# Selective scan on eight cores: the decays in two PSUM banks in place of four SBUF tiles

## The edit

The tile `da` is no longer allocated in SBUF. Its place is taken by two PSUM banks, 0 and 7, which no other instruction of this stage uses after the first projection has been copied out of bank 0. ScalarE's exponential now writes PSUM, VectorE's scan reads its first operand from PSUM, and ScalarE may be two steps ahead of the scan in place of four. Everything else stays.

```diff
--- before.py
+++ after.py
@@ -189,7 +189,7 @@
         bdt, na, dp = sb("bdt", [P, K2]), sb("na", [P, K2, NS]), sb("dp", [P, K2])
         xp, az, rz = sb("xp", [M, S]), sb("az", [P, K2, S]), sb("rz", [P, K2, S])
         dt, u = sb("dt", [P, K2, S]), sb("u", [P, K2, S])
-        da, dbx, h, hc = sb("da", [P, 4, S]), sb("dbx", [P, 4, S]), sb("h", [P, 2, S]), sb("hc", [P, 4, S])
+        dbx, h, hc = sb("dbx", [P, 4, S]), sb("h", [P, 2, S]), sb("hc", [P, 4, S])
         yd, wz, lz = sb("yd", [P, K2, S]), sb("wz", [P, K2, S]), sb("lz", [P, K2, S])
 
         rows, mid, rest, b_row = sb("rows", [3 * 2 * NS, S], BF16), sb("mid", [M, S], BF16), sb("rest", [M, S]), sb("b_row", [P, 3, S])
@@ -209,6 +209,7 @@
 
         arrive(nc, {**sig, **g["ln_sig"]}, sig["load"], pairs, rates)
         y_ps = [ps[1], ps[2]]
+        da = [ps[0], ps[7]]
         for b in range(B):
             with nc.Block() as block:
                 @block.tensor
@@ -302,9 +303,9 @@
                             row_of_b(n + 2)
                         if n == 0:
                             act.wait_ge(sig["dt"], k + 1)
-                        if i >= 4:
-                            act.wait_ge(sig["h"], i - 3)
-                        act.activation(da[:, i % 4, :], dt[:, k, :], ACT.Exp, scale=na[:, k, n:n + 1]).then_inc(sig["da"], 1)
+                        if i >= 2:
+                            act.wait_ge(sig["h"], i - 1)
+                        act.activation(da[i % 2][:], dt[:, k, :], ACT.Exp, scale=na[:, k, n:n + 1]).then_inc(sig["da"], 1)
                     for k in range(K2):
                         act.wait_ge(sig["turned"], k + 1)
                         act.activation(s_out[:, ds(b * CH, CH), k::2],
@@ -359,7 +360,7 @@
                         dve.wait_ge(sig["dbx"], i + 1)
                         if i >= 2:
                             dve.wait_ge(sig["hc"], i - 1)
-                        dve.tensor_tensor_scan(h[:, i % 2, :], da[:, i % 4, :], dbx[:, i % 4, :], 0.0, ALU.mult, ALU.add
+                        dve.tensor_tensor_scan(h[:, i % 2, :], da[i % 2][:], dbx[:, i % 4, :], 0.0, ALU.mult, ALU.add
                                                ).then_inc(sig["h"], 1)
                         if i >= 1:
                             read_out(i - 1)
```

## The computation

```python
dt = jax.nn.softplus(dt_x @ W_dt.T + b_dt)
A = -jnp.exp(A_log)
dA = jnp.exp(jnp.einsum('bld,dn->bldn', dt, A))
dBx = jnp.einsum('bld,bln,bld->bldn', dt, Bm, x)

def step(h, inp):
    dA_t, dBx_t, C_t = inp
    h = dA_t * h + dBx_t
    y_t = jnp.einsum('bdn,bn->bd', h, C_t)
    return (h, y_t)
...
y = ys.swapaxes(0, 1) + x * D
```

## Where the time went without the edit

| | |
|---|---|
| time, median of 3 runs | 1049.81 us (1046.0 to 1055.24) |
| profiled execution, its own time | 1052.98 us |
| span of its slowest core | 1051.3 us (the eight cores: 1036.3 to 1051.3 us) |
| VectorE busy over the span | 649.4 us (62%) |
| ScalarE busy | 470.1 us (45%) |
| GpSimd busy | 317.7 us (30%) |
| TensorE busy (matmul) | 825.1 us (78%) |
| the 32 scans on VectorE | 46.3 us, first start at 40.7 us, last at 108.2 us |

### Its profile

One profiled execution on the slowest core, in us unless ns is written; L12 is line 12 of the kernel. 1 busy time (PEld: TensorE's weight loads), 2 busy tenths in 40 slices (PEclk: granted clock), 3 DMA queues, 4 the chain that ended last, 5 costly groups with the idle time before them and its releaser, 6 DMA issues. The chain is left out here.

```text
span 1051.3 us, 13014 instructions; the slowest of 8 cores (1036.3 to 1051.3 us)
## 1 busy us (share of the span) xinstructions
PE 825.1 (78%) x4169; PEld 609.1 (58%) x4169; DVE 649.4 (62%) x1415; ACT 470.1 (45%) x960; POOL 317.7 (30%) x362
## 2 busy tenths in 40 slices
PE   2366794476788979889798897998576996689996
PEld 1121353254677557775577765797455885467775
DVE  3999445768784586855877658754424666246731
ACT  4344112474545655556555556533322333225542
POOL 1599000049985045750356603500010000000000
PEclk9599897678999999999999999999896998679998
DMA  5000003100300003000020020000098200200000
GB/s 150 0 1 1 0 1 86 41 1 21 101 22 1 21 1 101 21 1 21 1 93 30 1 74 14 2 1 2 10 373 222 80 1 0 91 1 1 1 2 10
DMA packets 17299, 42.03 MB, mean 40 GB/s; under 512 B 7376, under 2 KB 8688, under 8 KB 15184
## 3 DMA queue, kind: packets, MB, share of 16 engines
q1 hardware_dynamic: 15568, 30.86, 10.1%
q0 software_dynamic: 1664, 10.34, 3.0%
HBM read 36.67 MB, written 0.26 MB: 35 GB/s over the span
## 5 line engine op out<-in xcount | busy, mean ns | idle before, releaser
L1438 POOL TENSOR_SCALAR_AFFINE_SELECT dr_L<-dr_L 128x512 f32<-128x512 f32 x16 | 10.3, 648 | 266.7 <-DVE dr_L L1517 266.7
L980 PE MATMUL bank<-dr_W,dr_X 128*128 128x128 f32 x384 | 55.1, 288 | 31.2 <-DVE dr_W L1547 31.2
L980 PEld LDWEIGHTS bank<-dr_W,dr_X 128*128 128x128 f32 x384 | 49.2, 197 | 45.9 <-DVE dr_W L1547 43.1
L1499 DVE SCALAR_TENSOR_TENSOR dr_qkv<-bank,dr_cw,dr_qkv 128x511 f32<-128x511 f32 (+2 forms) x96 | 71.2, 747 | 7.5 <-ACT dr_qkv L1224 5.1
L329 POOL TENSOR_TENSOR ma_dbx<-ma_u,ma_b_row 128x512 f32<-128x512 f32 x32 | 67.1, 2133 | 13.9 <-DVE ma_u L346 13.9
L1296 ACT ACTIVATE dr_X<-bank 128x256 f32<-128x256 f32 x96 | 35.8, 382 | 77.2 <-PE bank L966 77.1
L230 PE MATMUL bank<-ma_hc,ident 128*128 128x512 f32 x64 | 40.8, 729 | 35.3 <-DVE ma_hc L355 35.3
L917 PE MATMUL bank<-xn_fm,dr_wq 128*128 128x512 f32 x128 | 61.9, 611 | 3.1 <-DVE dr_A L1530 3.1
L1465 POOL COPY dr_Lc<-dr_L 128x256 f32<-128x256 f32 x96 | 52.5, 600 | 8.6 <-PE bank L970 8.6
L479 PE MATMUL bank<-e_part,e_w 128*128 128x512 f32 (+1 forms) x200 | 53.3, 412 | 0.6 <-DVE shared L645 0.6
L362 DVE TENSOR_TENSOR_SCAN ma_h<-ma_da,ma_dbx 128x512 f32<-128x512 f32 x32 | 46.3, 1446 | 5.1 <-POOL ma_dbx L329 1.2
(11 more groups left out here) (370 smaller groups left out, 2279.8 us busy)
## 6 DMA issues: line engine op xcount, KB each, us to landing
e_w<-in_e_w POOLq DMA_DIRECT2D x4, 1328.0 KB, 15.7
dr_wq<-in_dr_wq SPq DMA_DIRECT2D x4, 1024.0 KB, 5.6
e_w<-in_e_w POOLq DMA_DIRECT2D x1, 2560.0 KB, 24.8
e_w<-in_e_w SPq DMA_DIRECT2D x1, 2048.0 KB, 10.1
dr_wg<-in_dr_wg SPq DMA_DIRECT2D x4, 512.0 KB, 7.1
dr_wo<-in_dr_wo SPq DMA_DIRECT2D x4, 512.0 KB, 4.1
mla_wo<-in_mla_wo SPq DMA_DIRECT2D x1, 2048.0 KB, 10.9
mla_wqn<-in_mla_wqn SPq DMA_DIRECT2D x1, 1536.0 KB, 9.3
```

Source lines behind the costliest of these rows:

```text
L980: last = pe.matmul(ps[WB[j]][:, HW + q * P:HW + (q + 1) * P], X[:, j, q, :], W[:, j, of_pair(q)], start=True, stop=True)
L1499: ins = dve.scalar_tensor_tensor(out=qkv[:, i, n:], in0=ps[TILE[i]][:, 0:S - n], scalar=cw[:, i, 3 - n:4 - n], in1=qkv[:, i, n:], op0=ALU. ...
```

## Expected

The prediction took VectorE to bound the stage: 29 steps times 0.20 us is 5.8 us, plus some 0.8 + 0.9 us at the start, together 7.5 us saved, giving 1042.5 us, range 1036 to 1050.

## Timing with the edit

The kernel now needs 0.62% less time.

| | before | after |
|---|---|---|
| time, median of 20 runs | 1052.78 us | 1045.88 us |
| ratio after / before | | 0.9938 (95% interval 0.9921 to 0.9955) |
| profiled execution, its own time | 1052.98 us | 1047.26 us |
| span of its slowest core | 1051.3 us | 1045.5 us |
| start of the first scan to start of the last | 67.55 us | 59.83 us |

The ratio is worth 6.5 us of 1052.78 (4.7 to 8.3 by the interval). The row on the scans takes the core with the longest span in each trace.

A forecast was written before the change was run, and what follows sets the result against it.

The forecast's parts named there:

- The competition ends when one operand of the scan is in PSUM: Scan loop: with decays in PSUM the scan falls to about 1.23 us, GpSimd's product toward 1.26 us.
- VectorE bounds the stage, and GpSimd only slows its scan: Scan loop: VectorE's scan (1.434 us), product with C (0.66 us) and a small gap set the 2.14 us step.
- The size: Scan loop: 29 steps times 0.20 us saved is 5.8 us; with the start, together 7.5 us.
- both readings: Old step: VectorE's chain sets it (the prediction's), or scan and GpSimd's product take turns and their sum sets it.
- The wrong reading: Old step: the prediction's view that VectorE's chain of scan and product sets it, GpSimd only slowing the scan to 1.43 us.
- The start gains 0.8 + 0.9 us: Second scan, which waited 1.16 us for GpSimd and ran 2.20 us: gains some 0.8 + 0.9 us with both products short.
- The shorter ring does not bite: ScalarE's decays, two tiles ahead: 0.71 us a decay, 0.60 us a row of B per two steps; about 0.7 us spare.
- The way to the slower side: Scan loop: contention stays, PSUM operand adds 0.06 us a scan (2 us), odd decays come late (5 us): 1057 us.
- Its third part: ScalarE's row of B makes each odd decay 0.3 us late, most easily while TensorE has half its clock: 5 us.

## Looking back

### Why the prediction came close, and which step of it was wrong

The main cause of the outcome: before the change, VectorE's scan and GpSimd's product `dbx` took turns, as the scan too read both its operands from SBUF, and a step of the scan loop lasted as long as one turn of each, 2.147 us. With the decays in PSUM the scan reads one operand from SBUF and they overlap; a step then lasts as long as VectorE's own scan and product with C, 1.93 us. From the first scan to the last it takes 59.83 us in place of 67.55, and the whole kernel 0.9938 (0.9921 to 0.9955) of its time, some 6.5 us of 1052.8.

The Trainium skill, page "SBUF — State Buffer", section "SBUF: two separate sides", has this as an exclusive lock: a VectorE operation with two SBUF inputs and a GpSimd operation that reads SBUF share a pair of ports, and whichever starts first holds it for the whole instruction while the other blocks. The traces agree on the order. In a run of the changed kernel whose product with C read its second operand from SBUF too, GpSimd once began 0.07 us ahead of that product: its record stayed at 1.26 us and VectorE's rose from 0.67 to 1.75 us. Where VectorE began 0.23 us ahead, its 0.67 us stayed and GpSimd's rose from 1.27 to 1.56. They differ a little on the extent: a turn of both took 2.147 us where the records of the two alone last 1.22 and 1.26 us, 2.48 together, so 0.33 us of the two overlapped. A part of this may be the tail of a record only, for on VectorE alone the product with C starts 0.08 us before the scan's record ends.

Point by point:

- **The competition ends when one operand of the scan is in PSUM: right, and shown.** It was inferred from three lengths in the old trace, the scan at 1.23 us with GpSimd idle and 1.43 us beside it, and the product with C, whose one operand was in PSUM already, at 0.66 us with GpSimd and, as the prediction read it, 0.63 us without. The 0.63 is a misreading: it is half of a row that holds two products whose records overlap, and one of them lasts 0.67 us at the mean (672 ns below). The inference stands, as the product is no longer beside GpSimd than without it. All scans now take 1.22 us and GpSimd's products 1.27 us. With the decays left in SBUF and the other operand taken from PSUM, the scans took 1.22 us as well and the kernel 0.9930 of its time. With the decays in SBUF and GpSimd's later products left out, the scans fell to 1.23 us and the kernel to 0.9933. The two products without GpSimd, in the kernel before from 108.5 us on, with busy us and mean ns of one:

```profile
L355 DVE TENSOR_TENSOR ma_hc<-ma_h,bank 128x512 f32<-128x512 f32 x2 | 1.3, 672 | 0.0
```

- **VectorE bounds the stage, and GpSimd only slows its scan: wrong for the kernel before.** This is the step that failed. With VectorE's product cut from 0.66 to 0.39 us in the kernel before, the step stayed at 2.15 us and the scan's record grew from 1.43 to 1.70 us: it was 0.21 us longer than the scan alone (1.22 us), then 0.48, and the excess is waiting. The alternation set the step. After the change the claim is true: the same cut took the step from 1.93 to 1.67 us.
- **The size was right all the same.** The old step less VectorE's own chain is the gain under both readings, so 0.20 us a step was forecast for 29 steps, 5.8 us; measured from the third scan to the last it was 62.26 us before and 56.30 after, 6.0 us. So the right size is no support for the step that failed. The wrong reading fails on a different change: it gives 7.5 us for the shorter product in the old kernel, where the time did not move clear of noise (0.9976, 0.9935 to 1.0017) and the way from the first scan to the last took 67.3 us in place of 67.55.
- **The start gains 0.8 + 0.9 us: right.** The time from the first scan's start to the third's fell from 5.29 to 3.53 us, 1.76 us.
- **The shorter ring does not bite: right but for one wait.** It cost 0.37 us of idle time once. The prediction counted 0.7 us to spare; in the steady loop the decay behind a row of B ends 1.16 us before its scan starts (58.66 and 59.82 us). Alone, with the decays in two SBUF tiles, it left the time at 0.9999 (0.9964 to 1.0034) of before.
- **The way to the slower side** had the competition stay and a PSUM operand add 0.06 us a scan. Neither came: the scan takes 1217 to 1224 ns with one operand in PSUM, and took 1.22 to 1.23 us with both in SBUF and GpSimd idle. Its third part, a row of B that makes each odd decay late by 0.3 us while TensorE runs at half its clock, came once in the trace: it is the 0.37 us, at the end of a stretch in which the matmuls ran at half pace.

The stage gave 7.7 us (67.55 less 59.83), the forecast was 7.5 us, the time shows 6.5 with an interval of 4.7 to 8.3. The stage's gain gets past the barrier: from the start of the first scan to VectorE's first instruction behind the barrier the median of the eight cores is 74.36 us in the trace before and 66.61 after, 7.75 us less. Whether the 1.2 us that the time lacks are lost behind it or are noise cannot be told from these runs. The time itself was forecast as 1042.5 us (range 1036 to 1050) and measured as 1045.88. Most of that difference is the starting point: the forecast went down from the 1049.81 us of three runs, and the median of twenty is 1052.78.

### What to carry to other kernels

Where a VectorE operation reads two SBUF tensors beside a busy GpSimd, take the recorded lengths of both as work plus waiting: compare them with the same operation while the other engine is idle, and see whether their unhindered lengths nearly add up to the step (here 1.22 and 1.26 us against 2.147). Where they did here, a shorter product on VectorE gave nothing, and one operand of the scan in PSUM freed both engines at once. A length that an engine shows as busy time is not proof that this engine sets the pace; cut it, and see whether the step follows.

### What the runs showed of the hardware that was not expected

- A wait for the other engine is recorded inside the instruction as busy time, not as idle time ahead of it. The kernel before shows GpSimd busy without a gap for 65.5 us; the same 31 products are 39.0 us of busy time in the changed kernel.

```profile
40.91 65.52 POOL L329 TENSOR_TENSOR ma_dbx<-ma_u,ma_b_row 128x512 f32<-128x512 f32 x31 [4.32 <-DVE ma_u L346]
```

- Of two operations in competition the one that began first lost nothing, even when it led by 0.07 us. So the moment at which an operation starts decides which engine pays, and in a steady loop it can be the one with time to spare: when the scan read its decays from PSUM and the product with C read both operands from SBUF, VectorE paid 1.1 and 1.0 us in two products and nothing in the steps after, while GpSimd's products mostly took 1.56 us in place of 1.27.
- TensorE's matmuls and its granted clock did not match at the start of the loop. In the changed kernel's trace the granted clock is 1.00 (2.4 GHz) from 40 to 60 us, and yet the matmuls that begin after 13 us of idle time run at half pace until about 51 us. Each step has two; the timeline shows 2.08 us for a pair, later 1.12 us:

```profile
47.91 2.08 PE L231 MATMUL bank<-ma_hc,ident 128*128 128x512 f32 x2
...
50.88 0.60 ACT L296 ACTIVATE ma_b_row<-bank 128x512 f32<-128x512 f32 x1 [2.87 <-PE bank L236]
...
61.68 1.12 PE L231 MATMUL bank<-ma_hc,ident 128*128 128x512 f32 x2 [0.37 <-DVE ma_hc L356]
```

  It is at the end of this slow stretch that ScalarE waited 2.87 us for TensorE's row of B (50.88 us), and the decay behind it was late by the 0.37 us that VectorE idled at 52.09. In the kernel before, where the granted clock is 0.50 (1.2 GHz) from 46 to 50 us, the first four of these matmuls took 4.22 us after 14.6 us of idle time, about as long as the 4.01 us after the change:

```profile
45.90 4.22 PE L230 MATMUL bank<-ma_hc,ident 128*128 128x512 f32 x4 [14.62 <-DVE ma_hc L355]
```

```profile
45.98 4.01 PE L231 MATMUL bank<-ma_hc,ident 128*128 128x512 f32 x4 [12.87 <-DVE ma_hc L356]
```

  The pace matches the one measured at the lower clock, which the changed kernel's trace does not record there. Whether that record or something else accounts for it was not tried.
